# Input loading moved into the first attention phase of an eight-phase kernel, with a new order of its steps and more buffers

## What was changed

The loading phase is gone. The first attention gets a function of its own. ScalarE's queue loads the context by halves and pieces (into the buffers that hold values later) and `x` by halves, SyncE's queue the weights, in the order values, keys, queries. New steps stand in the order: C splits a piece of the context, Y a piece of the first weights (high part on ScalarE, remainder on GpSimd), M takes statistics and roots of one half of the tokens, X norms and turns one tile of tokens. The first group has an order of its own, and TensorE's code for it stands outside the loop. In every later group each head goes key, query, score. Probabilities have four buffers, values eight; the two banks for turned probabilities and heads are shared by both, and the output product has two banks.

```diff
-def load_phase(nc, G, d):
-    with ExitStack() as ctx:
-        t = Tiles(nc, ctx, "load")
-        raw = t.sb("ctx_raw", [P, C, TOK])
-        x_in, ident_in = t.sem("x_in"), t.sem("ident_in")
-        ctx_in = [t.sem(f"ctx_in{c}") for c in range(C)]
-        hi_done, lo_done = t.sem("hi_done"), t.sem("lo_done")
-        block = ctx.enter_context(nc.Block())
-        @block.sync
-        def _(sp):
-            sp.dma_start(G.x[:], d["x"].rearrange("b p d -> p b d")).then_inc(x_in, 16)
-            for c in range(C):
-                sp.dma_start(raw[:, c, :], d["ctxT"][c]).then_inc(ctx_in[c], 16)
...
-L0 = Attention(
-    "l0", groups=8, dh=128, shared_kv=False, on_latents=False, scale=1.0, bias=True, mask="bool", rope=False,
-    order="aQ0 aK0 W0 aQ1 aK1 aS0 aQ2 aS1 aE0 aN0 aK2 aE1 W1 aQ3 aK3 aS2 aN1 aT0 aE2 aN2 W2 bQ0 bK0 aS3 aT1 "
-          "aE3 bQ1 bS0 aT2 aN3 aV0 W3 bK1 aT3 aV1 aA0 aV2 aA1 aV3 aO0 bQ2 aA2 bE0 bS1 bE1 bN0 aA3 bQ3 bT0 aO1 "
-          "bN1 bK2 W4 bK3 bT1 W5 bS2 bS3 bE2 bE3 bN2 bN3 aO2 W6 bV0 bT2 W7 bV1 bT3 W8 aO3 bA0 W9 bV2 bA1 W10 "
-          "W11 bO0 bV3 bA2 bO1 bA3 W12 W13 W14 bO2 bO3 W15")
...
+FIRST_GROUP = (
+    "aC0 Y0 aC1 Y1 aC2 Y2 aC3 Y3 aV0 Y4 aV1 aM0 Y5 aV2 Y6 aV3 Y7 aX0 aK0 Y8 aX1 Y9 aK1 Y10 aX2 bC0 bC1 bC2 bC3 aX3 "
+    "Y11 bV0 bM0 aQ0 aQ1 aS0 bX0 aK2 aE0 aS1 aN0 aQ2 bX1 aE1 aT0 aK3 aN1 bX2 aS2 aQ3 aT1 bX3 aE2 bK0 aN2 aS3 aT2 W0 "
+    "bQ0 aE3 W1 bK1 aN3 bS0 W2 bQ1 aT3 W3 bE0 bK2 aA0 bN0 bS1 aA1 aO0 bE1 aA2 aO1 bN1 aA3 ")
+EVERY_GROUP = (
+    "aK0 aQ0 W0 aK1 aS0 W1 aQ1 aE0 aV0 aN0 aS1 W2 aV1 aE1 aT0 aK2 aN1 W3 aQ2 aT1 aV2 aS2 aK3 aE2 aQ3 aN2 aV3 aT2 "
+    "aS3 bK0 aE3 bQ0 aN3 bK1 bS0 aT3 bQ1 bE0 aA0 bN0 bS1 aA1 bK2 bE1 aO0 aA2 bV0 bN1 aO1 aA3 ")
+REST_OF_GROUP = (
+    "bQ2 bT0 aO2 bS2 bT1 bK3 bE2 bQ3 bN2 W4 bV1 W5 bT2 bS3 W6 bV2 bE3 bN3 W7 W8 aO3 W9 bT3 W10 bV3 bA0 W11 bA1 W12 "
+    "bO0 bA2 W13 bO1 bA3 W14 bO2 W15 bO3 ")
...
+    NJ, NG, dh = 4, 8, P
+    FIRST, REST = in_steps(FIRST_GROUP + REST_OF_GROUP), in_steps(EVERY_GROUP + REST_OF_GROUP)
+    KINDS = ("K", "V", "Q")
+    HEADS = 2 * NJ
+    JOBS = sum(s[1] in KINDS for s in REST)
+    STAGES, NW = 4, 16
+    NY = 12
+    PROJ, SCORE, TURN, OUT = 0, 2, 4, 6
+    P_RING, H_RING, K_RING = 4, 2, 2
+    NORM_BANK, NORM_BANKS = 6, 2
...
+        with ExitStack() as early:
+            h, ln_w, mask_raw = (early.enter_context(nc.sbuf_tensor("l0_" + n, shape, F32)) for n, shape in (
+                ("h", [P, HB, D]), ("ln_w", [P, D]), ("mask_raw", [P, B * P // 4])))
+        wo = t.pair("wo", [dh, NJ, D])
+        stage = t.sb("stage", [P, STAGES, D])
+        q, k = t.sb("q", [dh, 2, HALF]), t.sb("k", [dh, K_RING, HALF])
+        v = t.sb("v", [P, 2 * HB, NJ * dh])
...
+        probs = t.sb("probs", [P, P_RING, HB * P])
...
+        def ctx_raw(half, c):
+            return v[:, half * HB + c, :]
...
+        def first_piece(n):
+            return (("wv", wv), ("wk", wk), ("wq", wq))[n // C], n % C
+        def piece(n):
+            return (("wo", wo), ("wk", wk), ("wq", wq), ("wv", wv))[n // C], n % C
...
+        def each_group(eng, group):
+            group(0, FIRST, True)
+            with eng.Fori(1, NG - 1) as g:
+                group(g, REST, True)
+            group(NG - 1, REST, False)
...
+            for n in range(NY):
+                (name, _), c = first_piece(n)
+                load(name, 0, c, n, n % STAGES)
...
+            def low_half(w, c, slot, place):
+                pool.wait_ge(w_hi, place + 1)
+                nc.gpsimd.tensor_tensor(w[1][:, c, :], stage[:, slot, :], w[0][:, c, :].bitcast(F32), ALU.subtract
+                                        ).then_inc(w_ready, 1)
+                pool.wait_ge(w_ready, place + 1)
+                pool.sem_inc(stage_free, 1)
...
+                for c in range(C):
+                    if steps is FIRST and half == 0 and n == 0:
+                        place = {"V": 0, "K": C, "Q": 2 * C}[kind]
+                        pe.wait_ge(w_ready, place + c + 1)
+                    if steps is FIRST and n == 0 and kind == "V":
+                        pe.wait_ge(ctx_out, half * C + c + 1)
+                    if kind == "K":
+                        last = product(nc, bank, at(wk, ALL, c, cols), at(G.ctx, ALL, c, toks), c == 0, c == C - 1)
+                    elif kind == "Q":
+                        last = product(nc, bank, at(wq, ALL, c, cols), at(G.xn, ALL, c, toks), c == 0, c == C - 1)
+                    else:
+                        m_tok = batch_no(half, n) * P
+                        last = product(nc, bank, at(G.ctx, ALL, c, slice(m_tok, m_tok + P)), at(wv, ALL, c),
+                                       c == 0, c == C - 1)
+                last.then_inc(job_done, 1)
...
+                at_start = steps is FIRST
+                for half, kind, n in steps:
+                    i, m = head_no(half, n), batch_no(half, n)
+                    if kind in KINDS:
+                        if half == 0 and n == 0 and not at_start:
+                            pe.wait_ge(w_ready, g * NW + NY - {"K": 2 * C, "Q": C, "V": 0}[kind])
+                        if at_start and n == 0 and kind == "Q":
+                            pe.wait_ge(xn_out, HB * (half + 1))
+                        job(g, steps, half, kind, n)
+                    elif kind == "X":
+                        tile = batch_no(half, n)
+                        bank = NORM_BANK + tile % NORM_BANKS
+                        if tile == 0:
+                            pe.wait_ge(ident_in, 16)
+                        pe.wait_ge(h_ready, tile + 1)
+                        if tile >= NORM_BANKS:
+                            pe.wait_ge(xn_out, tile - NORM_BANKS + 1)
+                        for c in range(C):
+                            last = nc.tensor.transpose(G.ps[:, bank, c * P:(c + 1) * P],
+                                                       norm_slot(tile)[:, c * P:(c + 1) * P], G.ident[:])
+                        last.then_inc(xn_turned, 1)
...
+                    elif kind == "A":
+                        bank_turned(g, steps, (half, kind, n))
+                        pe.wait_ge(turned_out, g * HEADS + NJ * (half + 1))
+                        pe.wait_ge(job_out, g * JOBS + job_no(steps, half, "V", n) + 1 + 2)
+                        bank = turn_bank(steps, (half, kind, n))
...
+            group(0, FIRST, True)
+            with pe.Fori(1, NG) as g:
+                group(g, REST, True)
...
+        @block.scalar
+        def _(a):
+            for c in range(C):
+                a.dma_start(ctx_raw(0, c), d["ctxT"][c][:, 0:HALF]).then_inc(ctx_in[c], 16)
+            a.dma_start(half_of(G.x, 0), d["x"][0:HB].rearrange("b p d -> p b d")).then_inc(x_in[0], 16)
+            a.dma_start(G.ident[:], d["ident"]).then_inc(ident_in, 16)
+            a.dma_start(ln_w[:], d["ln_w"].partition_broadcast(P)).then_inc(table_in, 16)
+            a.dma_start(half_of(v, 1), d["ctxT"][:, :, HALF:TOK].rearrange("c p t -> p c t")).then_inc(ctx_in[C], 16)
+            a.dma_start(half_of(G.x, 1), d["x"][HB:B].rearrange("b p d -> p b d")).then_inc(x_in[1], 16)
+            def high_half(w, c, slot, turns):
+                a.wait_ge(staged[slot], turns * 16 + 16)
+                nc.scalar.copy(w[0][:, c, :], stage[:, slot, :]).then_inc(w_hi, 1)
+            def normed(half, n):
+                tile = batch_no(half, n)
+                if tile >= HB:
+                    a.wait_ge(xn_turned, tile - HB + 1)
+                nc.scalar.activation(norm_slot(tile), G.x[:, tile, :], ACT.Identity, bias=shift[:, tile:tile + 1],
+                                     scale=rstd[:, tile:tile + 1]).then_inc(h_made, 1)
...
+                    if kind == "C":
+                        toks = slice(half * HALF, (half + 1) * HALF)
+                        a.wait_ge(ctx_in[C if half else n], 16)
+                        nc.scalar.copy(G.ctx[0][:, n, toks], ctx_raw(half, n)).then_inc(ctx_hi, 1)
+                    elif kind == "Y":
+                        (_, w), c = first_piece(n)
+                        high_half(w, c, n % STAGES, n // STAGES)
+                    elif kind == "W" and (more or n < NJ):
+                        if n == 0:
+                            a.wait_ge(projected, g * B + H_RING)
+                            if steps is FIRST:
+                                a.wait_ge(xn_turned, B)
+                                a.wait_ge(masked, 1)
+                        (_, w), c = piece(n)
+                        high_half(w, c, n % STAGES, (g * NW + NY) // STAGES + n // STAGES if steps is FIRST
+                                  else g * (NW // STAGES) + NY // STAGES + n // STAGES)
+                    elif kind == "M":
+                        cols = slice(half * HB, (half + 1) * HB)
+                        a.wait_ge(moments, half + 1)
+                        nc.scalar.activation(roots[:, :, cols], squares[:, :, cols], ACT.Sqrt).then_inc(rooted, 1)
+                        a.wait_ge(scaling, half + 1)
```

(57 more changed lines are left out.)

224 lines of the change are left out of this document (added).

## What the kernel has to compute

```python
# before each sub-layer, x is layer-normed; the first one then runs
def _L0_xattn_ref(hidden_states, key_value_states, attention_mask, position_bias, ln_weight, w_q, w_k, w_v, w_out):
    # hidden_states: the normed x; key_value_states: ctx_4096
    H, DH = 32, 128
    x = _rmsnorm(hidden_states, ln_weight)
    h_q = (x @ w_q.T).reshape(b, lq, H, DH)
    h_k = (key_value_states @ w_k.T).reshape(b, lk, H, DH)
    h_v = (key_value_states @ w_v.T).reshape(b, lk, H, DH)
    score = jnp.einsum('bqhd,bkhd->bhqk', h_q, h_k) + position_bias[None]
    score = jnp.where(m, score, -jnp.inf)
    score = jnp.where(m, jax.nn.softmax(score, axis=-1), 0.0)
    attn = jnp.einsum('bhqk,bkhd->bqhd', score, h_v).reshape(b, lq, H * DH)
    return hidden_states + attn @ w_out.T
```

## Baseline

| what | us |
|---|---|
| time, median of 3 | 2624.53 (2622.7 to 2628.49) |
| profiled execution, its own time | 2627.88 |
| its span in the trace | 2626.2 |
| TensorE (PE) busy | 2424.2 (92%) |
| VectorE (DVE) busy | 1178.3 (45%) |
| ScalarE (ACT) busy | 924.6 (35%) |
| GpSimd (POOL) busy | 895.5 (34%) |

### One profiled run, no edit

The page is one execution under the profiler, slowest core; times in us unless marked ns, Lnnn a source line. Parts: engine busy times, 40 slices in busy tenths (PEclk is TensorE's granted clock), DMA queues, the critical chain, the costliest instruction groups (busy, mean ns, idle before and its releaser), DMA issues. The chain is left out here.

```text
span 2626.2 us, 34970 instructions
## 1 busy us (share of the span) xinstructions
PE 2424.2 (92%) x11760; PEld 1963.3 (75%) x11760; DVE 1178.3 (45%) x2003; ACT 924.6 (35%) x2401; POOL 895.5 (34%) x681
## 2 busy tenths in 40 slices
PE   2999999999999979998999998769999999998999
PEld 1888888888888868886777776557777777776687
DVE  5223222232222344435444445766666676666422
ACT  3344444444443321114443443443343443334000
POOL 4132221322213157752222222025434443433442
PEclk9999999999999989999999998779999999999999
DMA  3020110211102032211000001111011110100111
GB/s 127 21 61 28 48 51 17 60 28 48 50 18 60 0 112 96 96 32 40 25 12 21 24 0 36 33 47 41 28 36 36 36 32 25 34 24 17 53 47 44
DMA packets 55354, 107.89 MB, mean 41 GB/s; under 512 B 7568, under 2 KB 12176, under 8 KB 55184
## 3 DMA queue, kind: packets, MB, share of 16 engines
q1 hardware_dynamic: 52288, 96.38, 12.5%
q0 software_dynamic: 3024, 11.01, 1.2%
HBM read 105.27 MB, written 2.10 MB: 41 GB/s over the span
## 5 line engine op out<-in xcount | busy, mean ns | idle before, releaser
L501 POOL TENSOR_TENSOR l_probs<-l_probs,l_recip 128x512 f32<-128x512 f32 (+1 forms) x160 | 193.8, 1211 | 763.1 <-DVE l_recip L821 449.7
L64 PE MATMUL ps<-l_wo_hi,l_heads_hi 128*128 128x512 f32 (+1 forms) x640 | 262.0, 409 | 29.5 <-DVE all_x L839 23.7
L64 PE MATMUL ps<-all_xn_hi,l_wq_hi 128*128 128x512 f32 (+1 forms) x640 | 261.3, 408 | 2.2 <-ACT l_q L662 2.2
L67 PE MATMUL ps<-all_xn_hi,l_wq_lo 128*128 128x512 f32 (+1 forms) x640 | 253.9, 397 | 0.0
L68 PE MATMUL ps<-all_xn_lo,l_wq_hi 128*128 128x512 f32 (+1 forms) x640 | 253.7, 396 | 0.0
L68 PE MATMUL ps<-l_wo_lo,l_heads_hi 128*128 128x512 f32 (+1 forms) x640 | 251.2, 393 | 0.0
L67 PE MATMUL ps<-l_wo_hi,l_heads_lo 128*128 128x512 f32 (+1 forms) x640 | 250.0, 391 | 0.0
L684 ACT ACTIVATE l_probs<-l_probs,l_neg_max 128x128 f32<-128x128 f32 x512 | 199.6, 392 | 121.2 <-DVE l_neg_max L809 65.6
L832 DVE TENSOR_TENSOR l_heads_lo<-ps,l_heads_hi 128x512 fp32r<-128x512 f32 (+1 forms) x160 | 110.0, 688 | 280.3 <-ACT l_heads_hi L698 278.9
L839 DVE TENSOR_TENSOR all_x<-all_x,ps 128x512 f32<-128x512 f32 x160 | 109.8, 686 | 268.5 <-PE ps L68 268.4
L698 ACT CAST l_heads_hi<-ps 128x512 fp32r<-128x512 f32 (+1 forms) x160 | 93.7, 586 | 299.3 <-PE ps L68 249.8
(11 more groups left out here) (301 smaller groups left out, 5631.4 us busy)
## 6 DMA issues: line engine op xcount, KB each, us to landing
l_stage<-in_l_wq SPq DMA_DIRECT2D x64, 256.0 KB, 2.6
l_stage<-in_l_wo SPq DMA_DIRECT2D x64, 256.0 KB, 2.6
glu_scales<-in_glu_scale SPq DMA_DIRECT2D x21, 512.0 KB, 4.1
glu_stage<-in_glu_w POOLq DMA_DIRECT2D x21, 512.0 KB, 5.1
l_stage<-in_l_wk SPq DMA_DIRECT2D x40, 256.0 KB, 2.6
l_stage<-in_l_wv SPq DMA_DIRECT2D x40, 256.0 KB, 2.6
moe_stage<-in_experts SPq DMA_DIRECT2D x32, 256.0 KB, 2.6
l_stage<-in_l_wq SPq DMA_DIRECT2D x16, 192.0 KB, 2.4
```

The lines of the kernel that those rows point to most:

```text
L64: ins = nc.tensor.matmul(out, wh, xh, start=first, stop=False)
L67: nc.tensor.matmul(out, wl, xh, start=False, stop=False)
L501: nc.gpsimd.tensor_tensor(pj, pj, recip[:, n, :].unsqueeze(2).to_broadcast([P, HB, NK]), ALU.mult).then_inc(probs_ready, 1)
```

## Timing with the edit

The edit saved 1.5% of the run time.

The kernel takes 2589.5 us (median of 4, 2582.63 to 2591.7) where the kernel before takes 2626.51 us (median of 4): a ratio of 0.9853, with a 95% interval of 0.9827 to 0.9879, or 37.0 us less.

The account below looks back on a forecast made before the run. TensorE was taken to bound the phase once it runs, with the gain at the start: 36.5 us there plus 1 to 2 us in later groups, 2624.5 - 38 = 2586.5 us; predicted 2587 us, range 2573 to 2604.

Parts of the forecast that it names:

- What the old start cost: Kernel before, start: first product at 55.68 us, slow matmuls about 2, a wait 2.2, low clock 0.17 x 10; about 61.5 us.
- What the new start costs: Kernel after, start: 8 + 3 + 4 + 5 + 5 = 25 us, a gain of 36.5 us over the old start.
- a first product at 8 us: New start: first pieces of context and values should be there and split at about 8 us.
- Pacing by the splits and the low clock: New start: the pieces' splits pace the first job, 3 us; matmuls at the low clock cost perhaps 4 us.
- The transposes: New start: the eight tiles' transposes, hidden until now, cost 5 us.
- VectorE was put at 5 us: New start: VectorE's steps per tile, besides splits and statistics, hold TensorE up some 5 us before the queries.
- values and keys projected while tokens are normed: New start: the change lets TensorE run four value jobs, two key jobs, another value job during the norm; no separate size.
- The later groups: Groups after the first: 8.5 us idle in 590; extra buffers win 1 to 2 us of it.
- The way to the other side: Eight groups: new order with two shared banks stalls TensorE 5.5 us each, 44 us; about 2632 us; slower by over 0.2%: 3%.

## Afterwards

### Why the prediction was right, and where its terms were off

The main cause of the measured 37.0 us is that TensorE no longer idles through loading and norm at the start. Undoing only the new start (load everything first, norm and turn all eight token tiles before any product) while keeping the new buffers and the new order of the later groups brought the time back to 2626.81 us, a ratio of 0.9997 (0.9987 to 1.0006) to the kernel before. The first product began at 55.68 us before, at 9.53 us after, and at 60.62 us with the old start put back; the first of the eight groups of heads ended at 171.1, 135.0 and 172.9 us. The times agree so closely because the start put back is 1.8 us slower than the old one while the later groups keep 2.5 us.

- **What the old start cost.** The forecast was 61.5 us, from the first product at 55.68 us, slow matmuls, one wait and a low clock. Measured: the first group ended at 171.1 us, the later ones take 765.6 / 7 = 109.4 us, so the start cost 61.7 us. Right.
- **What the new start costs.** The forecast was 25 us, with a first product at 8 us and 17 us of losses behind it; measured, with later groups of 763.2 / 7 = 109.0 us, 135.0 - 109.0 = 26.0 us. The sum was near, its terms less so. The first product came at 9.53 us, not 8. Pacing by the splits and the low clock were put at 3 + 4 us, one after the other; they fell together in the first value job, which took 9.53 to 15.35 us, 3.0 us more than a job of 2.8 us at the full clock, and the value job at 36.90 us lost another 5.1 - 2.8 = 2.3 us at the low clock. The transposes were put at 5 us: at the full clock four of them delay the next product by 0.4 us and at the low clock by about twice that, an estimate of 4 us for all eight tiles. VectorE was put at 5 us and held TensorE up for 4.3 us. Not in the sum were the waits for probabilities and heads in the first group, 3.0 us, of which a later group has 1.6 us too, so 1.4 us count here. These terms add up to 9.5 + 3.0 + 2.3 + 4 + 4.3 + 1.4 = 24.5 us; the last 1.5 us are not told apart. That the forecast came within 1 us of the measured 26.0 us is in part luck: four terms too high or too low by 0.7 to 1.7 us and two left out nearly cancel.
- **Where the gain comes from.** The forecast spoke of values and keys projected while tokens are normed, as if that were the change. It is about a third. With all products behind the norm of the first four tiles the first group ended 11.7 us later; with the other four tiles also ahead, another 16.3 us later; with all loading first as well, another 9.9 us (12.6 us where it was undone alone). The sum is 37.9 us against the 36.1 us by which the first group ended earlier. The largest part, 16.3 us, is that the queries of the first half of the batches need only half of the tokens normed; the rest is normed, and the mask is made, under products. This split holds for this order of undoing: the 16.3 us were measured only with the products already behind the norm. The forecast named neither this part nor the loading as a gain of its own; both were in it only by way of the early first product.
- **The later groups.** The forecast was 1 to 2 us from extra buffers. Measured 2.4 us over seven groups (765.6 to 763.2 us): near in size, but this step failed as it was put, for it saw one small effect where two larger ones nearly cancel. The new buffers and banks win 9.6 us: with them and the old order of steps the seven groups took 756.0 us. The new order gives 7.2 us of it back. And the extra probability buffers are not what wins in the new kernel: with two instead of four the seven groups took 763.2 us, the same. What vanished from the trace is the wait of 0.9 us a group for the single bank of the output product; that the second bank did it is read from the trace, and no run took it back alone.
- **The way to the other side.** It was that the new order, with two banks shared by turned probabilities and heads, stalls TensorE by 5.5 us a group. The direction was real, the size was 1.0 us a group; and it is the order and not the shared banks, since the old order with the same shared banks took the 756.0 us.

### What to carry to other kernels

When one engine bounds a kernel that starts with loading and a norm, ask for each product which inputs it needs and let it wait for those alone: half the tokens, one piece of the context, one piece of the weights. How much of an earlier first product comes off the end depends on what moves along with it. When all of the start began 12.8 us later, the first group ended 12.6 us later; when six jobs of values and keys alone were put behind the norm, so that the first product began 22.2 us later, it ended only 11.7 us later. A new order of steps and new buffers should be measured apart: here new banks and buffers that won 9.6 us paid for an order that cost 7.2 us, and a ring of probability buffers made deeper than the order of steps can use did nothing.

### What the runs showed of the hardware

A VectorE instruction with two inputs in SBUF takes longer while GpSimd splits weights. The kernel after, VectorE and GpSimd in the same stretch:

```profile
31.00 1.66 DVE L1922 SCALAR_TENSOR_TENSOR l_h<-l_h,l_ln_rrms,l_ln_w 128x512 f32<-128x512 f32 x1
...
33.61 1.15 DVE L1920 TENSOR_TENSOR all_x<-all_x,l_h 128x512 f32<-128x512 f32 x1 [0.36 <-ACT l_h L1816]
34.80 0.75 DVE L1922 SCALAR_TENSOR_TENSOR l_h<-l_h,l_ln_rrms,l_ln_w 128x512 f32<-128x512 f32 x1
...
30.82 1.28 POOL L1673 TENSOR_TENSOR l_wq_lo<-l_stage,l_wq_hi 128x512 fp32r<-128x512 f32 x1 [0.41 <-ACT l_wq_hi L1810]
32.95 1.27 POOL L1673 TENSOR_TENSOR l_wq_lo<-l_stage,l_wq_hi 128x512 fp32r<-128x512 f32 x1 [0.84 <-ACT l_wq_hi L1810]
```

The step at 31.00 us, beside a GpSimd split from 30.82 to 32.10 us, took 1.66 us; the same step at 34.80 us, after GpSimd's last one, took 0.75 us. With the old start put back, the last tiles were normed when GpSimd had nothing left:

```profile
58.32 0.69 DVE L1925 TENSOR_TENSOR all_x<-all_x,l_h 128x512 f32<-128x512 f32 x1
59.04 0.75 DVE L1927 SCALAR_TENSOR_TENSOR l_h<-l_h,l_ln_rrms,l_ln_w 128x512 f32<-128x512 f32 x1
```

TensorE's wait before a turned tile was 0.9 us for these last two tiles, against 1.35 to 2.4 us for the second to fourth tile of the same run, normed beside the splits. The Trainium skill, SBUF — State Buffer, section "SBUF: two separate sides", says that a VectorE instruction with two SBUF inputs and a GpSimd instruction that reads SBUF exclude each other for a whole instruction; the added 0.5 to 0.9 us here agree with waiting out part of a split of 1.3 us.

The new start also has a second slow stretch. TensorE waited 0.98 and 2.24 us between 31 and 36 us, and the clock that the chip granted it was 0.52 of full speed (2.4 GHz) between 36 and 42 us, near the lower of its two levels (1.2 GHz):

```profile
36.00:42.00 6.00, 5.83 (x17) 4.34 (x16) 5.93 (x15) 1.24 (x3) 1.76 (x1) 0.52 0.24 70
42.00:52.00 10.00, 10.00 (x52) 8.35 (x51) 6.85 (x14) 4.08 (x8) 0.00 (x0) 1.00 0.06 24
```

The value job in this stretch took 5.1 us instead of 2.8 us. In the kernel before the granted clock was 0.50 between 67 and 69 us, behind a wait of 2.2 us. So a wait can cost more than its length. The Trainium skill, TensorE: Matmul & The Clock Gate, section "Part 1: The HAM clock gate", says that the array runs at 1.2 GHz by default and after idling, and at 2.4 GHz once it has been kept busy; by that page's rule the slow first job at 9.53 us is the same effect, and the trace's matmuls, which start 0.43 us apart there and 0.23 us apart from 14.9 us on, agree.
